# The last attention unit of a two-layer graph kernel: subtractions a step sooner, the final maximum by key tile, outputs in other PSUM banks, and the closing normalisation tile by tile

## What was changed

A few subtractions of the maximum (pairs 243 to 247) are moved one to three steps forward. In step 255 the scores of the two key tiles are signalled, biased and folded into the maximum apart. The unit's first two pairs are split by key tile on VectorE and ScalarE. The last unit's outputs go to the two banks of scores and the two extra banks in place of the accumulators. The last pair's products run by output tile, and each tile is taken and its statistics made by itself. ScalarE normalises 14 of the 16 tiles as x*scale + bias, with the scale by GpSimd (a power of -0.5) for the first 12; VectorE normalises the last two. The statistics of the first 8 tiles stand beside steps 246 and 247 and beside the first pairs of the last unit; those of unit 30, and its output, stand before the low halves of the last two pairs.

```diff
@@ -680,7 +680,21 @@
     HS = NB * C
     BEHIND, LAG, RING, BIAS = 10, 11, 11, 3
     STEPS = PAIRS + LAG
-    TAIL = C
+    LAST = PAIRS - C
+
+    FIRST_IN = {PAIRS - 3: PAIRS - 12, PAIRS - 2: PAIRS - 11, PAIRS - 1: PAIRS - 9}
+    LAST_IN = {PAIRS - 4: PAIRS - 13, PAIRS - 2: PAIRS - 10}
+    SPLIT = 2
+
+    def subtracted_first(step):
+        return FIRST_IN.get(step, step - BEHIND)
+
+    def mark(p, part=RC - 1):
+
+        if p < LAST:
+            return p + 1
+        return LAST + (p - LAST) * RC + part + 1 if p < LAST + SPLIT else p + 1 + SPLIT
+
     VW = D + 2
     SQ, QUADS = 32, P // 32
...
+        def output(u, t):
+
+            if u < UNITS - 1:
+                return acc[:, t, :]
+            return score[:, t, :] if t < RC else extra[t - RC][:]
 
 
...
+
+        PARTS = [list(range(i * TPB, (i + 1) * TPB)) for i in range(NB - 1)] + [list(range(NT - TPB, NT - 2)), list(range(NT - 2, NT))]
+        EARLY = NB - 1
         block = ctx.enter_context(nc.Block())
 
...
             for c in range(C):
-                sp.wait_ge(normed, RC * (c + 1))
+                if c < C - 1:
+                    sp.wait_ge(normed, RC * (c + 1))
+                else:
+                    sp.wait_ge(normed_dve, RC)
                 sp.dma_start(out_v[:, c], y[:, c * RC:(c + 1) * RC, :]).then_inc(out_done, 16)
             sp.wait_ge(out_done, 16 * C)
...
+
+            def scale(part):
+
+                cols = slice(PARTS[part][0], PARTS[part][-1] + 1)
+                pool.wait_ge(var_done, part + 1)
+                pool.wait_ge(w_lo_pool, lows)
+                pool.wait_ge(capped_done, QUADS * (UNITS - 2 if part == 0 else UNITS))
+                nc.gpsimd.tensor_tensor(rstd[:, 2, cols], rstd[:, 0, cols], neg_half[:, cols], ALU.pow).then_inc(std_done, 1)
+                pool.wait_ge(std_done, part + 1)
+                nc.gpsimd.tensor_tensor(rstd[:, 3, cols], rstd[:, 1, cols], rstd[:, 2, cols], ALU.mult).then_inc(scaled, 1)
+                pool.wait_ge(scaled, part + 1)
 
             def cap(u):
...
                 u, j = divmod(step, C)
+                if step == LAST:
+                    scale(0)
                 if j == 1 and 0 < u <= UNITS:
                     cap(u - 1)
...
-                last.then_inc(scored, 1)
+                    if p == PAIRS - 1 or rc == RC - 1:
+                        last.then_inc(scored, 1)
+
+            def product(p, c, rc, t):
+                rows, o = slice(t * P, (t + 1) * P), output(p // C, t)
+                first, end = c == 0 and rc == 0, c == C - 1 and rc == RC - 1
+                v_hi, v_lo = vp_hi[:, c * RC + rc, :], vp_lo[:, c * RC + rc, :]
+                nc.tensor.matmul(o[:, 0:VW], pt_hi[p % 2][:, rc, rows], v_hi, start=first, stop=False)
+                nc.tensor.matmul(o[:, 0:D], pt_hi[p % 2][:, rc, rows], v_lo, start=False, stop=False)
+                return nc.tensor.matmul(o[:, 0:VW], pt_lo[p % 2][:, rc, rows], v_hi, start=False, stop=end)
 
             def attend(p):
                 u, c = divmod(p, C)
-                pe.wait_ge(pt_split, p + 1)
+                pe.wait_ge(pt_split, mark(p))
                 pe.wait_ge(x_free, at["vp", u // NB, c] + 1)
-                if c == 0 and u > 0:
+                if c == 0 and 0 < u < UNITS - 1:
                     pe.wait_ge(acc_free, u)
-                for rc in range(RC):
-                    first, end = c == 0 and rc == 0, c == C - 1 and rc == RC - 1
-                    v_hi, v_lo = vp_hi[:, c * RC + rc, :], vp_lo[:, c * RC + rc, :]
+                if p == LAST:
+                    pe.wait_ge(biased, PAIRS)
+                    pe.wait_ge(x_free, len(at))
+                if p < PAIRS - 1:
+                    for rc in range(RC):
+                        for t in range(TPB):
+                            last = product(p, c, rc, t)
+                    last.then_inc(attended, 1)
+                else:
                     for t in range(TPB):
-                        rows = slice(t * P, (t + 1) * P)
-                        nc.tensor.matmul(acc[:, t, 0:VW], pt_hi[p % 2][:, rc, rows], v_hi, start=first, stop=False)
-                        nc.tensor.matmul(acc[:, t, 0:D], pt_hi[p % 2][:, rc, rows], v_lo, start=False, stop=False)
-                        last = nc.tensor.matmul(acc[:, t, 0:VW], pt_lo[p % 2][:, rc, rows], v_hi, start=False, stop=end)
-                last.then_inc(attended, 1)
+                        for rc in range(RC):
+                            last = product(p, c, rc, t)
+                        last.then_inc(tile_done, 1)
 
...
             def exponentials(p):
-                act.wait_ge(shifted, p + 1)
+                act.wait_ge(shifted, mark(p))
...
+
+            def exponentials_of(p, rc):
+
+                act.wait_ge(shifted, mark(p, rc))
+                nc.scalar.activation(ring[p % RING][:, rc, :], ring[p % RING][:, rc, :], ACT.Exp, scale=2.0).then_inc(exp_done, 1)
+
+            def attention_hi_of(p, rc):
+                act.wait_ge(exp_done, mark(p, rc))
+                act.wait_ge(attended, p - 1)
+                nc.scalar.copy(pt_hi[p % 2][:, rc, :], ring[p % RING][:, rc, :]).then_inc(pt_hi_done, 1)
 
             def rows_hi(h):
...
+            def normalize(tiles, part):
+                act.wait_ge(scaled, part + 1)
+                for t in tiles:
+                    nc.scalar.activation(y[:, t, :], y[:, t, :], ACT.Identity, bias=rstd[:, 3, t:t + 1], scale=rstd[:, 2, t:t + 1]).then_inc(normed, 1)
 
             rows_hi(0)
...
                 h, s = divmod(step, HS)
-                if 0 <= step - BEHIND < PAIRS:
+                if step >= BEHIND and subtracted_first(step) == step - BEHIND:
                     exponentials(step - BEHIND)
+                if step >= BEHIND:
                     attention_hi(step - BEHIND)
+                if subtracted_first(step) > step - BEHIND:
+                    exponentials(subtracted_first(step))
+                if step in LAST_IN:
+                    exponentials(LAST_IN[step])
...
-            standard(EARLY, 1)
-            standard(LATE, 2)
+                if j == 2 and u > 0:
+                    masked_exponentials(u - 1)
+                if step == PAIRS - 5:
+                    normalize(PARTS[0], 0)
+
+            attention_hi(LAST - 2)
+            attention_hi(LAST - 1)
+            for p in range(LAST, LAST + SPLIT):
+                for rc in range(RC):
+                    exponentials_of(p, rc)
+                    attention_hi_of(p, rc)
+            masked_exponentials(UNITS - 1)
+            for p in range(LAST + SPLIT, PAIRS):
+                exponentials(p)
+                if p == PAIRS - 1:
+                    normalize(PARTS[1], 1)
+                attention_hi(p)
+
+            nc.scalar.activation(junk[:], ref_mask[:], ACT.Sqrt, scale=-1.0)
+            normalize(PARTS[2], 2)
+            standard(EARLY)
+            normalize(PARTS[EARLY], EARLY)
+            standard(EARLY + 1)
 
         @block.vector
...
 
+            def subtract_max_of(p, rc):
+
+                dve.wait_ge(spread, p // C + 1)
+                nc.vector.tensor_tensor(ring[p % RING][:, rc, :], ring[p % RING][:, rc, :], shift[:], ALU.subtract).then_inc(shifted, 1)
...
+                dve.wait_ge(attended, p - 1)
+                low(pt_lo[p % 2][:, rc, :], ring[p % RING][:, rc, :], pt_hi[p % 2][:, rc, :]).then_inc(pt_split, 1)
+
+            def last_fold():
+
+                dve.wait_ge(run_step, UNITS * (C - 1) - 1)
+                nc.vector.tensor_tensor(run[:, 0, :], run[:, 0, :], run[:, 1, :], ALU.max).then_inc(run_step, 1)
+
+            def last_scores(rc):
+                p = PAIRS - 1
+                dve.wait_ge(scored, p + rc + 1)
+                dve.wait_ge(bias_in[p % BIAS], 16 * (p // BIAS + 1))
+                dve.wait_ge(pt_split, p - RING + 1)
+                nc.vector.tensor_tensor(ring[p % RING][:, rc, :], score[:, rc, :], bias_t[p % BIAS][:, rc, :], ALU.add).then_inc(biased if rc == RC - 1 else half_step, 1)
+                if rc == 0:
+                    dve.wait_ge(half_step, 1)
+                    dve.wait_ge(run_step, UNITS * (C - 1))
+                else:
+                    dve.wait_ge(biased, PAIRS)
+                    dve.wait_ge(half_step, 2)
+                nc.vector.tensor_tensor(run[:, 0, :], run[:, 0, :], ring[p % RING][:, rc, :], ALU.max).then_inc(folded if rc == RC - 1 else half_step, 1)
 
             def masked_part(u):
...
+            def tile_sum(t):
+
+                n = (NB - 1) * TPB + t
+                cols = slice(n, n + 1)
+                dve.wait_ge(tile_done, t + 1)
+                dve.wait_ge(den_step, 3 * UNITS - 2 + 2 * t)
+                nc.vector.tensor_tensor(den[:, cols], output(UNITS - 1, t)[:, D:D + 1], masked_sum[:, cols], ALU.add).then_inc(den_step, 1)
+                dve.wait_ge(den_step, 3 * UNITS - 1 + 2 * t)
+                nc.vector.reciprocal(rden[:, cols], den[:, cols]).then_inc(den_step, 1)
+
```

(192 more changed lines are left out.)

## What the kernel has to compute

```python
def _layernorm(x, axis=-1, eps=1e-05):
    m = jnp.mean(x, axis=axis, keepdims=True)
    v = jnp.var(x, axis=axis, keepdims=True)
    return (x - m) / jnp.sqrt(v + eps)

def _L1_gnn_ref(x, spatial_encoding, edge_encoding, Wq, Wk, Wv, Wout):
    n, d = x.shape
    h = Wq.shape[1] // d
    scale = d ** (-0.5)
    q = (x @ Wq).reshape(h, n, d)
    k = (x @ Wk).reshape(h, n, d)
    v = (x @ Wv).reshape(h, n, d)
    a = jnp.einsum('hnd,hmd->hnm', q, k) * scale
    a = a + spatial_encoding + edge_encoding
    mask = spatial_encoding == 0.0
    a = jnp.where(mask, -1000000.0, a)
    a = jax.nn.softmax(a, axis=-1)
    a = jnp.where(mask, 0.0, a)
    out = jnp.einsum('hnm,hmd->hnd', a, v)
    out = out.transpose(1, 0, 2).reshape(n, h * d)
    return out @ Wout

    x = _layernorm(x + _L0_gnn_ref(...), axis=-1)
    x = _layernorm(x + _L1_gnn_ref(x, adj, adj, Wq, Wk, Wv, Wout), axis=-1)
```

## Baseline

| | |
|---|---|
| median of 3 runs | 2178.37 us (2175.43 to 2179.64) |
| the profiled execution, its span | 2179.65 us, 2177.6 us |
| busy: TensorE, VectorE, ScalarE, GpSimd | 2101.2, 1911.9, 1010.3, 706.2 us |
| chain that ended last | TensorE 75%, VectorE 6%, issue 2% |
| mean granted TensorE clock | 0.989 |

### One profiled run, no edit

The page is one execution under the profiler, slowest core; times in us unless marked ns, Lnnn a source line. Parts: engine busy times, 40 slices in busy tenths (PEclk is TensorE's granted clock), DMA queues, the critical chain, the costliest instruction groups (busy, mean ns, idle before and its releaser), DMA issues.

```text
span 2177.6 us, 37710 instructions
## 1 busy us (share of the span) xinstructions
PE 2101.2 (96%) x14608; PEld 1948.7 (89%) x14608; DVE 1911.9 (88%) x2517; ACT 1010.3 (46%) x1412; POOL 706.2 (32%) x660
## 2 busy tenths in 40 slices
PE   7999968998999999999999999999999999999996
PEld 6999957888999999999999999999999999999986
DVE  6999968999889898988889888988898889888888
ACT  5788742333444444344443544444444443444334
POOL 0444447666321342124212422143213321332000
PEclk9999989999999999999999999999999999999998
DMA  3544146444322332334223333333223323332211
GB/s 107 197 155 165 66 174 210 154 155 160 117 91 96 109 127 88 102 98 130 93 93 107 117 107 97 97 119 110 93 98 121 112 92 102 112 112 89 83 67 39
DMA packets 93473, 248.32 MB, mean 114 GB/s; under 512 B 13664, under 2 KB 37472, under 8 KB 91136
## 3 DMA queue, kind: packets, MB, share of 16 engines
q1 hardware_dynamic: 71728, 176.74, 24.8%
q0 software_dynamic: 20528, 68.31, 9.6%
q10 hardware_dynamic: 1056, 1.05, 0.1%
HBM read 208.29 MB, written 37.77 MB: 113 GB/s over the span
## 4 chain that ended last, share of the span: by engine, by line
PE 75%; DVE 6%; issue 2%; ACT 0%; POOL 0%; DVEq 0%; ACTq 0%
PE l_acc L995 10%; PE l_acc L997 10%; PE l_acc L996 10%; PE l_score L935 10%; PE l_score L936 10%; PE l_score L937 10%; PE l_extra L935 5%; PE l_extra L937 5%; PE l_extra L936 5%; DVE l_pt_lo L1111 1%; DVE l_ring L1251 1%; DVE l_ring L1188 0%; DVE xt L1251 0%; DVE xt L1188 0%; DVE l_run L1201 0%
## 5 line engine op out<-in xcount | busy, mean ns | idle before, releaser
L995 PE MATMUL l_acc<-l_vp_hi,l_pt_hi 128*128 128x258 f32 x2048 | 583.6, 285 | 14.9 <-DVE x L1277 9.9
L997 PE MATMUL l_acc<-l_vp_hi,l_pt_lo 128*128 128x258 f32 x2048 | 579.3, 283 | 0.0
L996 PE MATMUL l_acc<-l_vp_lo,l_pt_hi 128*128 128x256 f32 x2048 | 576.6, 282 | 0.0
L864 POOL TENSOR_TENSOR l_w_lo<-w_raw,l_w_hi 128x512 fp32r<-128x512 f32 x182 | 291.4, 1601 | 813.2 <-ACT l_w_hi L1027 812.0
L1047 ACT ACTIVATE l_ring<-l_ring 128x1024 f32<-128x1024 f32 x164 | 174.0, 1061 | 538.5 <-DVE l_ring L1251 538.5
L935 PE MATMUL l_score<-l_qt_hi,l_kt_hi 128*128 128x512 f32 x1024 | 408.7, 399 | 6.6 <-DVE l_ring L1188 4.8
L995 PEld LDWEIGHTS l_acc<-l_vp_hi,l_pt_hi 128*128 128x128 f32 x2048 | 388.5, 190 | 20.9 <-issue 10.9
L937 PE MATMUL l_score<-l_qt_hi,l_kt_lo 128*128 128x512 f32 x1024 | 405.8, 396 | 0.0
L936 PE MATMUL l_score<-l_qt_lo,l_kt_hi 128*128 128x512 f32 x1024 | 405.8, 396 | 0.0
L996 PEld LDWEIGHTS l_acc<-l_vp_lo,l_pt_hi 128*128 128x128 f32 x2048 | 390.3, 191 | 3.3
L997 PEld LDWEIGHTS l_acc<-l_vp_hi,l_pt_lo 128*128 128x128 f32 x2048 | 388.7, 190 | 0.0
(11 more groups left out here) (181 smaller groups left out, 4200.2 us busy)
## 6 DMA issues: line engine op xcount, KB each, us to landing
l_bias_t<-bias_scratch SPq DMA_DIRECT2D x224, 512.0 KB, 3.2
l_adj_n<-in_adj_dram SPq DMA_DIRECT2D x8, 2048.0 KB, 8.1
at_scratch<-l_raw SPq DMA_DIRECT2D x64, 256.0 KB, 2.1
l_bias_t<-at_scratch SPq DMA_DIRECT2D x32, 512.0 KB, 3.9
bias_scratch<-l_bias_t POOLq DMA_DIRECT2D x32, 512.0 KB, 3.6
w_raw<-in_L_gnn_Wv_dram POOLq DMA_DIRECT2D x64, 256.0 KB, 3.3
w_raw<-in_L_gnn_Wq_dram POOLq DMA_DIRECT2D x62, 256.0 KB, 3.3
w_raw<-in_L_gnn_Wk_dram POOLq DMA_DIRECT2D x56, 256.0 KB, 3.3
```

What stands on the lines that cost most here:

```text
L864: nc.gpsimd.tensor_tensor(lo, w_raw_tile(w), hi.bitcast(f32), ALU.subtract).then_inc(w_lo_pool, 1)
L995: nc.tensor.matmul(acc[:, t, 0:VW], pt_hi[p % 2][:, rc, rows], v_hi, start=first, stop=False)
L996: nc.tensor.matmul(acc[:, t, 0:D], pt_hi[p % 2][:, rc, rows], v_lo, start=False, stop=False)
L997: last = nc.tensor.matmul(acc[:, t, 0:VW], pt_lo[p % 2][:, rc, rows], v_hi, start=False, stop=end)
```

## A guess before measuring

TensorE was taken to bound the kernel over most of its length. Saving 12.7 us of waits and clock, less 2 given back, plus 2.7 at the end, takes 13.4 us off 2178.4: 2165 us, range 2160 to 2171.

## On the chip

The edit hardly moved the run time (-0.39%).

The changed kernel takes 2168.87 us (median of 5 runs, 2168.31 to 2169.08) against 2178.37 before: the ratio is 0.9961, with a 95% interval of 0.9949 to 0.9973. The forecast was 2165 us, and -13.4 us; the medians differ by 9.5 us.

A forecast was written before the change was run, and what follows sets the result against it.

The forecast's parts named there:

- The wait for the accumulators would go: Before the last unit's products TensorE waits 3.7 us for VectorE to empty the accumulators; outputs in other banks remove it.
- The waits for the low halves would go as well: After the last scores TensorE waits 4.1 us for the exponentials' low halves; earlier subtractions and maximum by key tile remove this.
- Most of the lost clock would come back: From 2120 to 2150 us the lowered granted clock costs 4.9 us; most of it goes with the waits.
- About 2 us would be given back by VectorE's load in the last unit: In the last unit subtractions, low halves, unit 30's output and statistics crowd VectorE, costing an estimated 2 us.
- The end would be 2.7 us shorter: After TensorE, VectorE's 7.3 us end becomes 4.6 us, tile by tile and with most normalising on ScalarE: 2.7 us less.
- The rival, a low clock through the whole last unit: New waits before the last unit slow all its 192 products: 23 us more, 2188 us; chance of slower 0.02.

## Looking back

### Why the forecast was right in direction and too large

**The main cause of the gain.** The kernel became 9.5 us faster mainly because the last unit writes its outputs to other PSUM banks. Before, TensorE waited 3.7 us until VectorE had emptied the accumulators, and then ran the next 24 products at a granted clock of 0.50. With only this part of the change made (and the emptying moved behind), TensorE's run from the last scores to its last product shrank from 47.8 to 42.4 us; the whole change brought it to 41.5 us. (That kernel as a whole was only 4.1 us faster, 2.0 to 6.3 by the interval, as its end grew by 1.2 us.) Most of the rest of the gain is the end: from the start of TensorE's last product to the end of VectorE's last instruction it took 7.6 us before and 5.0 after, and 6.7 us when the last four tiles were handled at once again. The earlier subtractions add to it: without them TensorE's run is 2.3 us longer.

**The wait for the accumulators would go: right**, with the clock behind it. After the wait the trace shows products 0.22 us apart, at a granted clock of 0.50, and without it 0.12 us apart, at 1.00. The Trainium skill, "TensorE: Matmul & The Clock Gate", section "What's actually happening", tells of two levels, 1.2 and 2.4 GHz; the two spacings, nearly a factor of two apart, agree.

**The waits for the low halves would go as well: this step failed.** The forecast counted 4.1 us of them, and the clock they cost, as saved. Pair 248 is the last unit's first, and pairs 244 to 247 are products that TensorE still has to make for the unit before. In the gaps up to pair 248 these waits went from 4.6 us only to 2.9 us, and pair 246 still ran at a granted clock of 0.67. What had been overlooked is a length, not an order: from the last scores the way leads over bias, maximum, transposes, subtraction, exponential and high half to the low halves of the last unit's first pair, 17.7 us before and 15.5 us in the changed kernel, and TensorE has 11.5 us of products from the unit before to fill it with. The difference was 6.2 and then 3.9 us, and TensorE lost 6.4 and then 4.4 us there, in waits and clock together. Taking two subtractions out of that way shortened it: with them put back it was 17.6 us, one wait grew from 2.7 to 4.8 us and TensorE's run by 2.3 us. Moving an instruction inside it did little to the waits: with pair 246's low half made ahead of the transposes, the waits of TensorE fell from 4.2 to 3.8 us and in part moved to the next two pairs. TensorE's run still fell by 1.5 us, as pair 246 kept the full clock and the way became 0.8 us shorter (ScalarE no longer waited for a buffer that pair 246's slow products held).

**Most of the lost clock would come back: half right.** Of 4.3 us that products took beyond 0.12 us each, 1.8 stayed, behind the 2.7 us wait. With that wait broken into three of at most 1.5 us, 0.6 us stayed.

**About 2 us would be given back by VectorE's load in the last unit: right in size, with some luck.** The waits before pairs 249, 254 and 255 are 0.5, 1.3 and 0.3 us, 2.1 in all; the largest stands behind unit 30's output, as had been said. But the 0.5 us is not only VectorE's load: VectorE stood idle for 0.6 us there until ScalarE had a high half, which in turn had waited for a buffer, and with pair 246's low half made earlier this wait was gone.

**The end would be 2.7 us shorter: right**, 7.6 to 5.0 us. By the run with four tiles at once 1.7 us of it belong to the tile-by-tile order; the 1.0 us that is left goes by subtraction to the 12 tiles that ScalarE normalises, and the traces agree: after the end of TensorE's last product VectorE began 1.1 us late before, and at once in that run.

So the forecast's sum, 12.7 us of waits and clock saved, less 2 given back, plus 2.7 at the end, had one mis-sized term: the 12.7 us measured 8.4 (5.84 of waits, counted as gaps between pairs, and 2.55 of clock), and the sum 9.0 us.

**The rival, a low clock through the whole last unit and so a slower kernel, didn't happen.** From 2140 us on, where the last unit's third pair begins, the granted clock is 1.00.

What stays open: with only the subtractions put back TensorE's run was 1.4 us longer than with the banks alone (43.8 and 42.4 us), though the way to the last unit's first low halves was as long (17.6 and 17.7 us). Of the 1.4 us 0.9 are the waits before pairs 249, 254 and 255 (2.1 us against 1.2), so the rest of the change, the split by key tile and the new order of the statistics, gained nothing ahead of the last unit and cost something inside it. Which of them costs it is not shown; neither was run alone.

### What to carry to other kernels

Before counting a wait as removed, follow the whole dependent way that ends in it and set its length against the work that the waiting engine has in hand: here reordering inside the way mostly moved the wait, and shortening the way removed part of it. A buffer that one stage still reads while the next wants to write costs the wait and then, here, the clock behind it (3.7 and 2.3 us); at the end of a kernel banks of a stage that has finished can serve instead. If a wait can't be avoided, several short ones can be cheaper than a long one: in one profiled execution each, a wait of 2.7 us cost 1.2 us of clock in the 24 products behind it, and waits of 0.5, 1.5 and 0.7 us cost 0.1 us at most each.

### What the runs showed of the hardware

Waits of TensorE of up to 1.7 us, counted as gaps between pairs, left the next pair at full pace, while those of 2.2 (before), 2.8 (after), 3.8 (before) and 5.0 us (subtractions put back) were followed by one of 4.0 to 5.1 us in place of 2.8, from the first product to the last. How often such a wait is harmless can't be told from so few.

A pass of VectorE over 512 columns took 0.69 us and over 1024 columns 1.22, so halving a pass adds about 0.16 us; the split of the last unit's first two pairs by key tile pays this. The Trainium skill, "VectorE: DVE Perf Modes", section "The TRN2 errata — SBUF-src ops pay a fixed extra latency per instruction", says that one large tile pays such a cost once and many small ones pay it each time; these two durations agree.
